# Batch-norm statistics of a fusion layer gathered block by block within the recurrence before it

## The chip, the cores and the metric
The kernel is a two-layer decoder (16 batches of 128 tokens, 128 features) and runs on the 8 cores of one Trainium2 chip. Every core computes the first attention and the recurrence for all 16 batches, and everything behind them for its own two batches, which come first in its order. The metric is the device time of the slowest core in microseconds (us).

## The reference
What the change touches is the second and third sub-layer:

```python
def step(W, x_t):                       # _L0_xattn_ref, lr = 1/128
    pre = jnp.einsum('boi,bi->bo', W, x_t)
    y_t = jax.nn.sigmoid(pre)
    dW = jnp.einsum('bo,bi->boi', y_t, x_t) - (y_t ** 2)[..., None] * W
    return (W + lr * dW, y_t)
...
def _gated_bottleneck(x2d, conv_w, conv_b, gamma, beta, lin_w, lin_b):   # _L0_ffn_ref, twice
    xc = jnp.einsum('ngf,gf->ng', x2d.reshape(n, g, 4), conv_w) + conv_b
    mean = jnp.mean(xc, axis=0)
    var = jnp.mean((xc - mean) ** 2, axis=0)
    xn = (xc - mean) * jax.lax.rsqrt(var + BN_EPS) * gamma + beta
    xa = jax.nn.gelu(xn, approximate=False)
    return xa @ lin_w.T + lin_b
...
x = _layernorm(x + _L0_xattn_ref(x, ctx_1024), axis=-1)
x = _layernorm(x + _L0_ffn_ref(x, ...), axis=-1)
```

The recurrence goes over the 128 tokens. The batch norm of the fusion layer takes its mean and variance over all 16 x 128 normalised tokens, for 2 x 32 groups of 4 features (the G2 = 64 group products xc). From these come gated scores per token; the 32 best of each token are kept.

## The kernel before, in words
Stages follow each other with a barrier of all engines (L77 to L79). The order within a stage is written out by hand: each engine has its own program, with semaphore waits.

**Recurrence (`recurrence`, L545).** The 128 tokens are taken in NBLK = 16 blocks of C = 8, for all batches at once. In a block VectorE and ScalarE take eight steps in turn: VectorE's scan (L1023) gives the next token's product, ScalarE the sigmoid (L950) and its square (L955), VectorE the decays (L1015), GpSimd the products with the block's grams (L789). The last decay of a block is followed by t0 (L996) and by TensorE's transpose of the coefficients (L859); ScalarE copies it (L945), TensorE multiplies (L863, L864), and the first sigmoid of the next block can start (L1005, L950). After that copy ScalarE also writes the block's outputs to YT (`keep_y`, L930). GpSimd masks the next grams after the last step (`mask`, L771) and makes U (L797), which TensorE transposes (L869).
TensorE's work beside the steps depends on the block. In an even block (j == 0): U's transpose, a product (L878), the grams of the two next blocks (`grams`, L833), then 8 clock-keeping products of 128 columns for each of steps 4 to 7 (`beside_steps`, L139), each after that step's sigmoid. In an odd block: products with all earlier blocks, two passes for each batch (L840, L841, L904), and L908; then nothing until the next block. In the last block: clock keeping for all eight steps. Float32 products run in two passes, each with its own weight load. ScalarE keeps the next grams at the end of a block (`keep_gram`, L925).

**Fusion stage (start of `own_batches`, L1077).** In four quads of batches: TensorE transposes the outputs (L1216), VectorE adds x (L1519) and takes statistics (L1522, L1525), GpSimd the power to -0.5 (L1159), VectorE and ScalarE normalise (L1501, L1393), TensorE transposes (L1236), ScalarE copies (L1387), TensorE makes the group products (`xc`, L1210), VectorE their statistics (L1545, L1547). Then small steps to scale and bias (L1549 to L1560), the gelu (L1404), and TensorE's scores (L1255), from which on only the own two batches are computed. Clock-keeping products (L139) lie between.

## Time and profile before
| | us |
|---|---|
| median of 3 runs (lowest, highest) | 537.1 (536.45, 537.74) |
| the profiled execution's own time | 538.94 |
| its span, slowest core (core 2) | 537.1 |
| spans of the 8 cores | 530.8 to 537.1 |
| granted TensorE clock of core 2, mean | 0.863 |
| recurrence, first sigmoid to fusion stage | 262.4 to 402.4 |
| fusion stage to its score product L1255 | 402.4 to 420.9 |

Times in the rows are counted from the start of the span. PE is TensorE, PEld its weight loads, DVE VectorE, ACT ScalarE, POOL GpSimd, SP the queue of transfers. In brackets stands how long the engine was idle before an instruction and what released it. The granted clock is a share of 2.4 GHz: 1.0 or 0.5. A row of busy time by stretch holds the stretch and its length, the busy time of PE, PEld, DVE, ACT and POOL with their counts, the mean granted clock, the share of the DMA engines and GB/s.

### The profile page before, as it was taken

Reading aid. Unit: us, or ns where it says so; the run is one execution under the profiler, and the core shown is the slowest. Engines: PE = TensorE matmul, PEld = TensorE weight load, DVE = VectorE, ACT = ScalarE, POOL = GpSimd, SP = SyncE. Lnnn points to the kernel's source line nnn. Section 1 sums busy time; section 2 is a strip of 40 time slices with the busy share of each in tenths; the row PEclk is TensorE's granted clock in tenths of the full one; section 3 lists DMA queues with packets and bytes.
Section 4 is the critical chain, followed back from the end, with each engine's and each line's share of the span. In section 5 each row is a group of like instructions: output and inputs, shape, how many; then the busy total and the mean of one; then the engine's idle time right before and its main releaser. Section 6 shows DMA issues by size and latency. Waiting matters only on the chain. (4 is left out here: it accounts for less than half of the span.)

```text
span 537.1 us, 10272 instructions; the slowest of 8 cores (530.8 to 537.1 us)
## 1 busy us (share of the span) xinstructions
PE 450.2 (84%) x2459; PEld 350.0 (65%) x2459; DVE 392.9 (73%) x1950; ACT 384.1 (72%) x1392; POOL 170.4 (32%) x260
## 2 busy tenths in 40 slices
PE   4989999999999999986338777786678399798995
PEld 2767888888888888756126655675474247375894
DVE  1699888999999989756378787787858765353764
ACT  2599999999999999942266666666654649392762
POOL 0135334433443333423233434433313229000000
PEclk7899999999999999997657667776659769897998
DMA  8670000000000000024301231214000000000000
GB/s 182 211 239 0 2 1 2 1 2 0 2 0 2 0 2 0 2 82 179 122 6 51 86 89 50 84 46 129 2 1 1 1 0 2 0 2 1 0 1 11
DMA packets 9380, 21.43 MB, mean 40 GB/s; under 512 B 2508, under 2 KB 5384, under 8 KB 8808
## 3 DMA queue, kind: packets, MB, share of 16 engines
q1 hardware_dynamic: 9176, 20.25, 12.5%
q10 hardware_dynamic: 144, 0.52, 0.3%
q8 instruction: 20, 0.33, 0.3%
q14 instruction: 40, 0.33, 0.2%
HBM read 19.79 MB, written 0.19 MB: 37 GB/s over the span
## 5 line engine op out<-in xcount | busy, mean ns | idle before, releaser
L245 POOL TENSOR_TENSOR a_P<-a_P,a_rl 128x512 f32<-128x512 f32 x64 | 66.7, 1042 | 123.7 <-DVE a_rl L495 123.7
L404 ACT ACTIVATE a_P<-a_E,a_least 128x128 f32<-128x128 f32 x256 | 100.0, 398 | 0.0
L502 DVE CUSTOM_DVE_ANT_0 a_E<-a_sp,causal 128x128 f32<-128x128 f32 x256 | 57.9, 282 | 0.5 <-PE a_sp L146 0.5
L950 ACT ACTIVATE rec_YC<-rec_PN 128x32 f32<-128x32 f32 x128 | 29.8, 233 | 35.0 <-DVE rec_PN L1023 17.5
L454 DVE TENSOR_TENSOR a_ZL<-a_zp,a_ZH 128x512 fp32r<-128x512 f32 x57 | 39.5, 692 | 17.9 <-ACT a_ZH L390 16.0
L404 ACT ACTIVATION_READ_ACCUMULATOR a_P<-a_E,a_least 128x1 f32 x256 | 49.8, 194 | 0.0
L789 POOL TENSOR_TENSOR rec_gt<-rec_GW,rec_YC 128x80 f32<-128x80 f32 (+2 forms) x90 | 31.5, 350 | 53.3 <-ACT rec_YC L950 51.5
L521 DVE TENSOR_TENSOR a_PTL<-a_tp,a_PTH 128x512 fp32r<-128x512 f32 x64 | 43.6, 681 | 3.2 <-ACT a_PTH L430 3.0
L533 DVE TENSOR_TENSOR a_OL<-a_op,a_OH 128x512 fp32r<-128x512 f32 x64 | 43.5, 680 | 1.0 <-ACT a_OH L436 1.0
L436 ACT CAST a_OH<-a_op 128x512 fp32r<-128x512 f32 x64 | 37.9, 592 | 5.9 <-PE a_op L146 3.0
L339 PE MATMUL a_tp<-ident,a_P 128*128 128x128 f32 x256 | 38.4, 272 | 0.7 <-POOL a_P L245 0.7
L430 ACT CAST a_PTH<-a_tp 128x512 fp32r<-128x512 f32 x64 | 37.9, 593 | 0.4 <-PE a_tp L339 0.3
L339 PEld LDWEIGHTS a_tp<-ident,a_P 128*128 128x128 f32 x256 | 31.7, 141 | 9.3 <-POOL a_P L245 1.5
L1015 DVE SCALAR_TENSOR_TENSOR rec_CF<-rec_sq,rec_CF 128x16 f32<-128x16 f32 (+7 forms) x128 | 31.2, 244 | 7.2 <-ACT rec_sq L955 7.1
L390 ACT CAST a_ZH<-a_zp 128x512 fp32r<-128x512 f32 x57 | 33.6, 589 | 2.2 <-PE a_zp L146 2.1
L1023 DVE TENSOR_TENSOR_SCAN rec_PN<-rec_YC,rec_W 128x64 f32<-128x64 f32 x112 | 31.3, 280 | 3.7 <-ACT rec_YC L950 1.8
L955 ACT ACTIVATE rec_sq<-rec_YC 128x16 f32<-128x16 f32 x128 | 29.4, 230 | 4.2
L139 PEld LDWEIGHTS rec_np<-still 128*128 128x128 bf16 x288 | 27.3, 135 | 7.8 <-DVE rec_W L1065 5.8
L144 PE MATMUL a_op<-a_PTH,a_XSH 128*128 128x512 f32 x64 | 30.8, 481 | 0.7 <-DVE a_PTL L521 0.6
L139 PE MATMUL rec_np<-still 128*128 128x128 bf16 x288 | 28.1, 287 | 1.8 <-DVE rec_W L1046 1.0
L1159 POOL TENSOR_TENSOR rstd<-rstd,half 128x4 f32<-128x4 f32 (+1 forms) x8 | 7.1, 890 | 67.2 <-DVE rstd L1616 56.1
L144 PE MATMUL a_zp<-a_XH,a_MH 128*128 128x512 f32 x57 | 22.7, 398 | 4.6 <-DVE a_ML L448 3.8
(335 smaller groups left out, 1325.9 us busy)
## 6 DMA issues: line engine op xcount, KB each, us to landing
rec_GW<-gstore SPq DMA_DIRECT2D x15, 512.0 KB, 3.8
DWT<-in_dwT SPq DMA_DIRECT2D x1, 1664.0 KB, 9.7
GP<-in_gpT SPq DMA_DIRECT2D x1, 1664.0 KB, 9.7
UP<-in_upT SPq DMA_DIRECT2D x1, 1664.0 KB, 13.2
CTXT<-in_ctxT SPq DMA_DIRECT2D x1, 1024.0 KB, 8.6
XT<-in_xT SPq DMA_DIRECT2D x1, 768.0 KB, 9.6
rec_UT<-rec_uTk SPq DMA_DIRECT2D x12, 64.0 KB
CTXT<-in_wk ACTq DMA_DIRECT2D x1, 512.0 KB, 6.5
```

The source lines that it names most:

```text
L139: nc.tensor.matmul(bank_ap, still[:, 0:P], still[:, 0:columns], start=True, stop=True)
L144: nc.tensor.matmul(out_ap, lh, rh, start=start, stop=False)
L245: nc.gpsimd.tensor_tensor(Pb[:, n % 3], Pb[:, n % 3], rl[:, n % 2, :].unsqueeze(2).to_broadcast([P, HU, S]), ALU.mult).then_inc(pn_ready, 1)
L339: ins = nc.tensor.transpose(tp[n % 2][:, h, :], Pb[:, n % 3, h, :], ident[:])
L390: nc.scalar.copy(ZH[:, m // 4 % 2, m % 4], z_bank(m)[:]).then_inc(zh_ready, 1)
L404: ins = nc.scalar.activation(Pb[:, n % 3, h, :], Eb[:, n % 2, h, :], ACT.Exp, scale=-1.0, bias=least[:, n % 2, h:h + 1], accum_out=total[: ...
L430: nc.scalar.copy(PTH[:, n % 2], tp[n % 2][:]).then_inc(pth_ready, 1)
L436: nc.scalar.copy(OH[:, n // 4 % 2, :, n % 4, :], op[n % 2][:]).then_inc(oh_ready, 1)
L454: nc.vector.tensor_tensor(ZL[:, m // 4 % 2, m % 4], z_bank(m)[:], ZH[:, m // 4 % 2, m % 4].bitcast(F32), ALU.subtract).then_inc(zl_ready, 1)
L502: ins = nc.vector.tensor_tensor_reduce(Eb[:, n % 2, h, :], sp[n % 2][:, h, :], nmask[:], 1.0, MOST, ALU.add, ALU.min, accum_out=least[:, n ...
L521: nc.vector.tensor_tensor(PTL[:, n % 2], tp[n % 2][:], PTH[:, n % 2].bitcast(F32), ALU.subtract).then_inc(ptl_ready, 1)
L533: nc.vector.tensor_tensor(OL[:, n // 4 % 2, :, n % 4, :], op[n % 2][:], OH[:, n // 4 % 2, :, n % 4, :].bitcast(F32), ALU.subtract).then_in ...
```

## The change
The statistics of the batch norm are computed without normalising the other 14 batches. With v = y + x, the group product of the normalised token is (W'v) / sd, where W' is the group matrix less its mean over the features. In each block TensorE multiplies the block's v by W' and by a column of 1/128 (the token's mean), and v squared by that column (`group_products`, two blocks after the block itself). GpSimd makes v instead of ScalarE's copy. For every four blocks, GpSimd computes the tokens' 1/sd and 1/var, and `group_sums` lets TensorE sum the products weighted by them. The fusion stage does the last two blocks' products and the last four blocks' sums itself, and normalises only the own two batches. Two decays whose results nothing reads are left out, and the last block's clock keeping starts at step 4. The core of the diff (lines removed from the fusion stage's programs are left out):

```diff
+            nc.gpsimd.tensor_tensor(WC[:, G * v:G * v + G], groups[:], convw[:, v:v + 1].to_broadcast([P, G]), ALU.mult)
...
+gp0_rest = gp[0][:, 3, :]
+terms, term_sums = gp0_rest[:, 0:G2 + 2], gp0_rest[0:G2, G2 + 8:G2 + 8 + 2 * (NBLK // 4 - 1)].rearrange("p (m i) -> p m i", m=2)
...
+        if k % 4 == 2 and k > 2:
+            i = (k - 6) // 4
+            four = slice(4 * i, 4 * i + 4)
+            pool.wait_ge(terms_kept, 4 * i + 4)
+            nc.gpsimd.tensor_tensor(mm[:], UU[:, four, 1], UU[:, four, 1], ALU.mult).then_inc(mm_ready, 1)
+            nc.gpsimd.tensor_scalar(vv[:], UU[:, four, 0], EPS, None, ALU.add).then_inc(vv_ready, 1)
+            pool.wait_ge(mm_ready, i + 1)
+            pool.wait_ge(vv_ready, i + 1)
+            nc.gpsimd.tensor_tensor(vv[:], vv[:], mm[:], ALU.subtract).then_inc(vr_ready, 1)
+            pool.wait_ge(vr_ready, i + 1)
+            nc.gpsimd.tensor_tensor(RR[:, four, 0], vv[:], half[:, 0:4], ALU.pow).then_inc(rr_ready, 1)
+            pool.wait_ge(rr_ready, 2 * i + 1)
+            nc.gpsimd.tensor_tensor(RR[:, four, 1], RR[:, four, 0], RR[:, four, 0], ALU.mult).then_inc(rr_ready, 1)
+        if k:
+            pool.wait_ge(y_ready, C * k + C)
+            before = slice(C * k - C, C * k)
+            nc.gpsimd.tensor_tensor(YT[:, before, :], fresh(1 - j, slice(0, C)), XTt[:, before, :], ALU.add).then_inc(sum_ready, 1)
...
+    nc.tensor.matmul(terms[:, 0:G2], ident[:], WC[:], start=True, stop=False)
+    nc.tensor.matmul(terms[:, 0:G2], minus[:], WC[:], start=False, stop=True).then_inc(wcx_ready, 1)
+    def group_products(m):
+        need(pe, terms_kept, m)
+        if m == 0:
+            pe.wait_ge(wcx_kept, 1)
+            pe.wait_ge(gram_kept, 3)
+        pe.wait_ge(sum_ready, m + 1)
+        nc.tensor.matmul(terms[:, 1:], YT[:, C * m:C * m + C, :].rearrange("p t b -> p (t b)"), WCX[:], start=True, stop=True)
+        pe.wait_ge(sumsq_ready, m + 1)
+        nc.tensor.matmul(terms[:, 0:1], SQT[:, m % 2], WCX[:, 0:1], start=True, stop=True).then_inc(terms_ready, 1)
+    def group_sums(i):
+        pe.wait_ge(rr_ready, 2 * i + 2)
+        pe.wait_ge(terms_squared, 4 * i + 4)
+        for v in range(2):
+            for m in range(4 * i, 4 * i + 4):
+                ins = nc.tensor.matmul(term_sums[:, v, i:i + 1], U2[:, m] if v else UU[:, m, 2:], RR[:, m, v:v + 1],
+                                       start=(m == 4 * i), stop=(m == 4 * i + 3))
+        ins.then_inc(parts_ready, 1)
...
+                need(pe, terms_kept, k - 2)
                 grams(k + 2, 0)
+            if k >= 2:
+                group_products(k - 2)
...
         if k == NBLK - 1:
+            group_products(k - 2)
+            group_sums(2)
             pe.wait_ge(rest_ready, RESTS * k + 1)
-            beside_steps(k, range(0, C))
+            beside_steps(k, range(4, C))
             return
...
+        if k >= 3:
+            group_products(k - 2)
+        if k % 4 == 3 and k > 3:
+            group_sums((k - 7) // 4)
...
-    def keep_y(k):
-        act.wait_ge(y_ready, C * k + C)
-        nc.scalar.copy(YT[:, C * k:C * k + C, :], fresh(k % 2, slice(0, C))).then_inc(yt_ready, 1)
+    def square_sums(m):
+        act.wait_ge(sum_ready, m + 1)
+        need(act, terms_ready, m - 1)
+        nc.scalar.activation(SQT[:, m % 2], YT[:, C * m:C * m + C, :].rearrange("p t b -> p (t b)"), ACT.Square).then_inc(sumsq_ready, 1)
+    def keep_terms(m):
+        act.wait_ge(terms_ready, m + 1)
+        nc.scalar.copy(UU[:, m], terms).then_inc(terms_kept, 1)
+    def square_terms(m):
+        act.wait_ge(terms_kept, m + 1)
+        nc.scalar.activation(U2[:, m], UU[:, m, 2:], ACT.Square).then_inc(terms_squared, 1)
...
-            keep_y(k - 1)
+            if k >= 2:
+                square_sums(k - 2)
+            if k >= 3:
+                square_terms(k - 3)
...
+                act.wait_ge(wcx_ready, 1)
+                nc.scalar.copy(WCX[:, 1:], terms[:, 0:G2]).then_inc(wcx_kept, 1)
                 keep_gram(0)
...
+        need(act, terms_ready, k - 1)
+        if k % 4 == 3 and k > 3:
+            act.wait_ge(parts_ready, (k - 7) // 4 + 1)
         if k < NBLK - 1:
             keep_gram(k + 1)
             keep_next(k + 1, 1 - j)
+        if k >= 2:
+            keep_terms(k - 2)
...
-    keep_y(NBLK - 1)
+    square_terms(NBLK - 3)
+    act.wait_ge(parts_ready, NBLK // 4 - 1)
+    nc.scalar.copy(sums[:], term_sums)
...
-            if s:
+            if s and not (k == NBLK - 1 and s >= C - 2):
...
+    last = slice(S - C, S)
+    nc.vector.tensor_tensor(YT[:, last, :], fresh(1, slice(0, C)), XTt[:, last, :], ALU.add)
...
-    for q in range(quads):
-        pool.wait_ge(l1["var"], q + 1)
-        power(l1, slice(4 * q, 4 * q + 4))
+    pool.wait_ge(l1["var"], 1)
+    power(l1, TOK)
+    pool.wait_ge(g["bn"], 2)
+    nc.gpsimd.tensor_tensor(RR[:, LAST, 0], vv[:], half[:, 0:4], ALU.pow).then_inc(g["rr"], 1)
...
+        ins = nc.tensor.transpose(bank[5][:, b, :], YT[:, :, b], ident[:])
+    ins.then_inc(l1["yt"], 1)
+    for m_ in range(2):
+        block_of = YT[:, S - (2 - m_) * C:S - (1 - m_) * C, :].rearrange("p t b -> p (t b)")
+        nc.tensor.matmul(bank[3][:, m_, 1:G2 + 2], block_of, WCX[:], start=True, stop=True)
+    pe.wait_ge(g["sq"], 1)
+    for m_ in range(2):
+        ins = nc.tensor.matmul(bank[3][:, m_, 0:1], SQO[:, m_], WCX[:, 0:1], start=True, stop=True)
+    ins.then_inc(g["up"], 1)
+    for b in range(OWN):
+        pe.wait_ge(l1["x"], b + 1)
+        ins = nc.tensor.transpose(bank[0][:, b, :], X[:, b, :], ident[:])
+    ins.then_inc(l1["t"], 1)
+    pe.wait_ge(g["rr"], 1)
+    pe.wait_ge(g["uu"], 2)
+    for v in range(2):
+        if v == 1:
+            pe.wait_ge(g["rq"], 1)
+        for k in range(NBLK - 4, NBLK):
+            ins = nc.tensor.matmul(bank[4][0:G2, 0, v:v + 1], U2[:, k] if v else UU[:, k, 2:], RR[:, k, v:v + 1],
+                                   start=(k == NBLK - 4), stop=(k == NBLK - 1))
+    ins.then_inc(g["sum"], 1)
+    pe.wait_ge(l1["xt"], 1)
+    nc.tensor.matmul(bank[2][0:G2, TOK, :], WC[:], XT[:, TOK, :], start=True, stop=True).then_inc(g["xc"], 1)
+    for b in range(OWN):
+        ins = nc.tensor.matmul(bank[6][:, b, :], XT[:, b, :], ffw[:], start=True, stop=True)
+    ins.then_inc(g["full"], 1)
...
+    nc.scalar.activation(SQO[:], YT[:, S - 2 * C:S, :].rearrange("p (m t) b -> p m (t b)", m=2), ACT.Square).then_inc(g["sq"], 1)
+    act.wait_ge(g["up"], 1)
+    nc.scalar.copy(UU[:, NBLK - 2:], bank[3][:, 0:2, 0:G2 + 2]).then_inc(g["uu"], 1)
+    nc.scalar.activation(U2[:, NBLK - 2:], bank[3][:, 0:2, 2:G2 + 2], ACT.Square).then_inc(g["uu"], 1)
+    act.wait_ge(l1["t"], 1)
+    nc.scalar.copy(XT[:, TOK, :], bank[0][:, TOK, :]).then_inc(l1["xt"], 1)
+    act.wait_ge(g["xc"], 1)
...
+    dve.wait_ge(l1["yt"], 1)
+    for b in range(OWN):
+        nc.vector.bn_stats(stats[:, b, :], bank[5][:, b, :]).then_inc(l1["st"], 1)
+    for b in range(OWN):
+        dve.wait_ge(l1["st"], b + 1)
+        nc.vector.bn_aggr(moments[:, b, :], stats[:, b, :]).then_inc(l1["stats"], 1)
+    dve.wait_ge(l1["stats"], OWN)
+    nc.vector.tensor_scalar(rstd[:, TOK], moments[:, TOK, 1], EPS, None, ALU.add).then_inc(l1["var"], 1)
+    dve.wait_ge(g["uu"], 1)
+    nc.vector.tensor_tensor(mm[:], UU[:, LAST, 1], UU[:, LAST, 1], ALU.mult).then_inc(g["bn"], 1)
+    dve.wait_ge(g["bn"], 1)
+    nc.vector.scalar_tensor_tensor(vv[:], UU[:, LAST, 0], EPS, mm[:], ALU.add, ALU.subtract).then_inc(g["bn"], 1)
+    nc.vector.tensor_reduce(part[:], sums[:], AX.X, ALU.add).then_inc(g["bn"], 1)
+    dve.wait_ge(g["bn"], 3)
+    nc.vector.tensor_scalar(part[:], part[:], 1.0 / (B * S), None, ALU.mult).then_inc(g["bn"], 1)
+    dve.wait_ge(l1["rstd"], 1)
+    for b in range(OWN):
+        nc.vector.tensor_scalar(X[:, b, :], bank[5][:, b, :], moments[:, b, 0:1], rstd[:, b:b + 1],
+                                ALU.subtract, ALU.mult).then_inc(l1["x"], 1)
+    dve.wait_ge(g["rr"], 1)
+    nc.vector.tensor_tensor(RR[:, LAST, 1], RR[:, LAST, 0], RR[:, LAST, 0], ALU.mult).then_inc(g["rq"], 1)
+    dve.wait_ge(g["sum"], 1)
+    dve.wait_ge(g["bn"], 4)
+    nc.vector.scalar_tensor_tensor(bag[:], bank[4][0:G2, 0, 0:2], 1.0 / (B * S), part[:], ALU.mult, ALU.add).then_inc(g["bn"], 1)
+    dve.wait_ge(g["bn"], 5)
+    nc.vector.scalar_tensor_tensor(nvar[:], bag[:, 0:1], bag[:, 0:1], bag[:, 1:2], ALU.mult, ALU.subtract).then_inc(g["bn"], 1)
+    dve.wait_ge(g["bn"], 6)
+    nc.vector.tensor_scalar(brs[:], nvar[:], -1.0, EPS, ALU.mult, ALU.add).then_inc(g["ve"], 1)
```

## Rows read from the trace of the kernel before

**Rows 1.** Busy time by stretch: even block, odd block, fusion stage.
```profile
296.50:305.10 8.60, 6.98 (x38) 5.41 (x39) 6.68 (x45) 5.88 (x31) 3.53 (x8) 0.52 0.32 106
305.10:313.50 8.40, 6.02 (x52) 5.05 (x48) 6.63 (x44) 5.67 (x29) 3.26 (x8) 0.89 0.16 36
402.40:420.90 18.50, 15.60 (x72) 8.09 (x72) 14.43 (x68) 8.61 (x19) 5.76 (x10) 1.00 0.01 1
```

**Rows 2.** Chain that ended last, fusion stage: start us, us, what.
```profile
403.55 0.61 DVE RES L1519
...
418.11 0.64 PE own_bank L1243 x4
...
420.91 1.15 PE own_bank L1255 x4
```

**Rows 3.** Timeline, fusion stage: start us, us, engine, line, operation, idle time before.
```profile
402.43 1.28 ACT L1382 ACT_TABLE_LOAD   x1 [2.47 <-PEq L79]
...
402.47 1.14 PE L1216 MATMUL own_bank<-ident,YT 128*128 128x128 f32 x8 [1.51 <-PEq L79]
...
403.73 0.20 ACT L1382 ACTIVATE warm<-half 128x1 f32<-128x1 f32 x1
...
405.62 1.01 POOL L1159 TENSOR_TENSOR rstd<-rstd,half 128x4 f32<-128x4 f32 x1 [7.43 <-DVE rstd L1527]
...
411.97 1.07 PE L1210 MATMUL own_bank<-XT,own_WC 128*64 128x512 f32 x2
...
414.59 0.19 PEld L1210 LDWEIGHTS own_bank<-XT,own_WC 128*64 128x64 f32 x2 [0.17 <-issue]
...
419.16 0.14 DVE L1549 TENSOR_SCALAR own_brs<-own_bag 64x1 f32<-64x1 f32 x1
...
435.13 0.71 POOL L1159 TENSOR_TENSOR rstd<-rstd,half 128x2 f32<-128x2 f32 x1 [11.93 <-DVE rstd L1616]
```

**Rows 4.** Timeline of TensorE, recurrence blocks 4 (even) and 5 (odd).
```profile
300.50 2.32 PE L833 MATMUL rec_gp<-XTt 128*128 128x256 f32 x4
302.62 2.99 PE L139 MATMUL rec_np<-still 128*128 128x128 bf16 x32
305.44 0.28 PE L859 MATMUL rec_ctp<-ident,rec_CF 128*128 128x128 f32 x1
...
307.44 3.20 PE L904 MATMUL rec_rp<-rec_GF,rec_UT 128*128 128x16 f32 x28
310.48 1.09 PE L908 MATMUL rec_rp<-rec_gm,rec_uTk 128*128 128x256 f32 x2
313.56 0.47 PE L859 MATMUL rec_ctp<-ident,rec_CF 128*128 128x128 f32 x1 [2.00 <-DVE rec_CF L1015]
```

**Rows 5.** Timeline of ScalarE, block 0.
```profile
263.63 0.48 ACT L925 COPY rec_graw<-rec_gp 128x384 f32<-128x384 f32 x1
...
266.04 0.23 ACT L950 ACTIVATE rec_YC<-rec_PN 128x32 f32<-128x32 f32 x1 [1.93 <-DVE rec_PN L1023]
```

**Rows 6.** Timeline of TensorE on core 5, within an odd block.
```profile
289.81 3.15 PE L904 MATMUL rec_rp<-rec_GF,rec_UT 128*128 128x16 f32 x14
```

**Rows 7.** Groups by form, GpSimd, 260 to 438: busy us, mean ns, idle before.
```profile
L797 POOL TENSOR_TENSOR rec_U<-rec_CF,rec_RA 128x128 f32<-128x128 f32 x14 | 6.4, 460 | 0.0
...
L1173 POOL TENSOR_TENSOR own_bqu<-umask,colb 128x4 f32<-128x4 f32 x1 | 0.2, 196 | 0.0
```

**Rows 8.** Timeline, end of the recurrence: TensorE's last group.
```profile
399.26 1.70 PE L139 MATMUL rec_np<-still 128*128 128x128 bf16 x18
```

**Rows 9.** Timeline, block 4: decays of VectorE, a product of GpSimd beside one.
```profile
303.00 0.23 DVE L1015 SCALAR_TENSOR_TENSOR rec_CF<-rec_sq,rec_CF 128x80 f32<-128x80 f32 x1
...
303.04 0.28 POOL L789 TENSOR_TENSOR rec_gt<-rec_GW,rec_YC 128x16 f32<-128x16 f32 x1 [0.41 <-ACT rec_YC L950]
...
304.05 0.26 DVE L1015 SCALAR_TENSOR_TENSOR rec_CF<-rec_sq,rec_CF 128x112 f32<-128x112 f32 x1
```

119 lines of the change are left out of this document (30 added, 89 removed).

## The prediction

> **What bounds the kernel now.** I read the page first, then the busy time by stretch, the chain of waits, the timeline of each engine, and the groups by form. The kernel is a row of stages with a barrier between them, so a change is worth what it takes off the chain of its own stage. Two stages are touched. The fusion stage starts at 402.4 on the slowest core and its score product (L1255) starts at 420.9. These 18.5 us are bound neither by one engine nor by a transfer: TensorE is counted busy 15.6 us, VectorE 14.4, ScalarE 8.6 and DMA 0.01 of its share [rows 1]. The chain runs over VectorE's adds and statistics for 16 batches, then over TensorE's group products, and reaches L1255 at 420.91 [rows 2]. The recurrence before it is a strict chain of 16 blocks of some 8.5 us. The reader is to see in its stretches that TensorE runs at a granted clock of 0.52 in an even block and 0.89 in an odd one [rows 1], and in its timeline that this matters: after an even block, the transpose that opens the next block (L859, 305.44) starts when the last of 32 clock-keeping products has gone; after an odd block L859 has been preceded by 2.00 us of idle TensorE [rows 4].
>
> **Fusion stage, what goes.** Of 16 batches 14 are no longer added, measured, normalised, transposed and multiplied. T is the start of the stage, 402.43. L1255 now starts at T + 18.5.
>
> **Fusion stage, what is left**, in its new order:
> - TensorE: two transposes (1.14 for eight, so 0.3), then the products of two blocks, 4 passes, and of their squares, 4 passes. A pass with 128 columns of weights and few moving ones takes 0.114 at full clock (3.20 for 28), 0.225 at half (3.15 for 14) [rows 3, 4, 6]. That gives T + 1.3.
> - ScalarE copies the result, VectorE makes two small instructions of 0.15 (as L1549 [rows 3]): T + 2.1. Beside it GpSimd raises the own two batches to the power, 0.71, from about T + 1.6 to T + 2.3. Then comes the power over four token rows, 1.01 [rows 3]: T + 3.4.
> - 16 passes with 64 columns of weights and one moving column. Two weight loads of that width took 0.19 [rows 3], so 0.1 a pass: T + 5.1. At half clock it would be 1.6 more.
> - Two more small VectorE instructions, 0.3, then from L1549 on as before, 420.91 less 419.16, or 1.75: T + 7.2 [rows 2, 3]. The product with the own batches' XT (L1210 took 1.07 for two of twice the width, so 0.3) and its copy end before this. ScalarE's table load of 1.28 lies in the gap and ends near T + 3.4.
> With 0.4 for handovers and a short stretch at half clock I put L1255 at T + 7.7, so the stage gains 10.8 us; bounds 8.5 and 11.3. What follows L1255 works on two batches already and stays.
>
> At this load a rule can be weighed. Row: the load starts at 402.43 and the function it is for at 403.73, 1.3 later [rows 3]. The Trainium skill, ScalarE: Activation LUTs, What ACT_TABLE_LOAD costs, puts a switch at 1.28 us plus a drain of 1.38. By the row the copies after it are done near T + 4.6, by the page near T + 6.0; the sum would grow by 0.3 at most, as the bias of the gelu is due at T + 6.6 anyway. I go by the row.
>
> **Recurrence, what comes.** Removed are ScalarE's copy into YT, the last two decays, and four of eight steps of clock keeping in the last block. Added, in block order:
> - Block 0. ScalarE now waits for four more passes of TensorE and copies the weights (0.2) before it keeps the first grams at 263.63, and GpSimd's first mask and VectorE wait behind that: sigmoid L950 at 266.04 had already waited 1.93 [rows 5]. Four passes are 0.46 to 0.9: plus 0.8.
> - Even blocks 2 to 12. The four passes of group products are put between the grams (L833, 2.32) and the clock keeping (32 products, 2.99). TensorE has no pause from 300.50 to L859 [rows 4], so nothing covers them: 4 x 0.225 = 0.9 at half clock, 0.46 at full, six times: 2.8 to 5.4. Against this stands that the clock rises in the midst of this work, at a time not tied to the block (on core 5 some far products of an odd block ran at 0.225 a pass [rows 6]): when a block comes later, more of its queue falls behind the rise and runs twice as fast. So a delay in one pair of blocks is partly won back in the next. I count 1.5 for all six. Block 14 has a pause there and costs 0.1.
> - Odd blocks. The same four passes go behind L908, where TensorE idled 2.00 us [rows 4]: nothing, as long as the clock is up in the odd block. In blocks 7 and 11 also 16 passes with 64 columns of weights, at half clock (L859 after it ran in 0.47 where 305.44 took 0.28): 0.65 of 0.225 by the ratio of the loads, 2.3 in all. 0.9 + 2.3 less the 2.0 of pause is 1.2 of L859's start, and ScalarE waits for the same passes before it keeps the next grams: 1.2 each, 2.4 for two; bounds 0 (full clock: 0.46 + 1.6) and 3.5. Half of it I expect to be won back as above: 1.2. In block 15 they end before the clock keeping and cost nothing.
> - GpSimd. The sum of a block is one instruction of 128x128, 0.46, and lies after the last sigmoid and before the mask, where GpSimd waits anyway. In blocks 6, 10, 14 comes a chain of five: four of 0.20 and a power of 1.01, some 2.2 with handovers, against 1.1 of pause [rows 3, 7]. The mask is needed a block later; only U comes 0.8 late and TensorE reads it behind the first far products. 0.3 for all.
> - ScalarE. Square and square of terms replace a copy of 0.4 before the first sigmoid, and the copy of terms sits before the next transpose is ready. Hidden; without that cover 0.2 a block, 3.
> - Tail. TensorE's clock keeping ended at 400.96 and held the barrier [rows 8]; with 32 instead of 64, paced by the sigmoids, it ends 0.5 earlier: minus 0.5, bounds 0 and 1.
> Sum of the recurrence: 0.8 + 1.5 + 0.1 + 1.2 + 0.3 - 0.5 = +3.4; without any winning back 0.8 + 5.4 + 0.1 + 2.4 + 0.3 = +9.0, with a clock that stays up +1.0 less 0.5.
>
> The sum of GpSimd runs beside VectorE's last decay, which is on the path. Rows: a decay of 80 elements took 0.23 with a GpSimd product beside it, one of 112 took 0.26 with none [rows 9]; the slope is that of the elements. The Trainium skill, GPSIMD Engine Reference, Specifications, says that GpSimd's SBUF interfaces are shared with VectorE and contend with instructions of two SBUF inputs, as the decay is. By the rule the change would pay here in every block; the trace does not agree, and I count nothing.
>
> **Sum.** -10.8 + 3.4 = -7.4. The profiled execution took 538.94 (a span of 537.1 and 1.84 around it), so it would take 531.5; the median of the runs, 537.1, lies 1.84 below that execution, so the runs would give 529.7.
>
> **The rivals.**
> - Nothing is won back in the recurrence. For it: TensorE has no pause in even blocks. Against: the rise is not tied to the block, as another core shows whose far products ran partly at half clock [rows 6]. -10.8 + 9.0 - 0.5 = -2.3: 534.8.
> - The additions are hidden: more work keeps the clock up, so group products and sums cost half and fit the pause. -10.8 + 0.5: 526.8. For it: less idle time on TensorE per block. Against: the block's long row of far products did not keep it up.
> - The fusion stage is worth less: its products run at half clock from the start, since only half of the clock keeping precedes it. Gain 8.5, not 10.8: 532.0.
> - GpSimd's sum and the decay do contend: the two overlap by about 0.3 in 14 blocks, 4.2 more: 533.9. Against it speak rows 9.
> - Slower: the odd blocks lose the high clock. The 32 far products (L904) are then 0.225 a pass (3.15 for 14 [rows 6]), 7.2 instead of 3.6; they start 2.3 after the last decay (307.44 less 305.1), L908 takes 1.1 and the group products 0.9, so TensorE ends near 11 us in a block of 8.5. Six such blocks grow by 2.5 each, 15: -10.8 + 0.8 + 0.1 + 0.3 - 0.5 + 15 = +4.9, so 542.0. It decides once the rise comes later than the first half of the odd block; on the profiled core it came before L859 (0.28 [rows 4]). For it speaks the 0.9 of work that is put ahead of the clock keeping.
> - That it doesn't do what it says can't be here: the 14 batches are gone from the code of the stage.
>
> **Chances.** Forecast 529.7: 48%. Nothing won back 17%, hidden 15%, half clock in fusion 8%, contention 5%, slower 7%. The likeliest one's own range is 527.5 to 532; the range of 8 in 10 reaches to the hidden case and to nothing won back: 525.8 to 535. About 0.2% can be told from no change here, 1.1 us: faster 0.91, same 0.03, slower 0.06.
>
> **What would show it.** L1255 starting 7 to 9 us after the stage's first instruction; the stage's start 3 to 4 us later; the transpose after even blocks 0.3 to 1 later against the decay before it, and the sigmoid of blocks 8 and 12 about 1 later. In block 0 the gram copy behind a weights copy. Wrong would be: an L859 successor delayed by over 1 us in every block, a load of a table ahead of the first Square, or decays longer than 0.29.

## The result and the profile after

| | before | after |
|---|---|---|
| median of 19 runs each, us | 537.74 | 535.89 |
| the profiled execution's own time, us | 538.94 | 537.02 |
| its span and slowest core | 537.1, core 2 | 535.2, core 1 |

The change makes the kernel 0.4% faster: the ratio is 0.9958, with a 95% interval of 0.9944 to 0.9973. That is 2.2 us, where 7.4 were forecast; 535.9 also lies above the range of 525.8 to 535. The direction was right and the size wrong. The ratio leaves out one run of the kernel after, of 555.4 us, in which one die ran at a lower clock (0.79 to 0.82); the two medians of the table differ by 1.9 us.

Where the time went is read from stage times of the two profiled executions, each on its slowest core. The recurrence is counted from its first to its last sigmoid, the tail from there to VectorE's first instruction of the fusion stage, the fusion stage up to its score product, the selection from there to the first attention product, and the rest to the end.

| us | before | after | difference | forecast |
|---|---|---|---|---|
| up to the first sigmoid | 262.41 | 263.38 | +1.0 | 0 |
| recurrence | 136.63 | 140.93 | +4.3 | +3.9 |
| tail | 3.45 | 3.40 | -0.05 | -0.5 |
| fusion stage | 18.42 | 9.64 | -8.8 | -10.8 |
| selection | 18.90 | 19.46 | +0.6 | 0 |
| the rest | 97.35 | 98.42 | +1.1 | 0 |

The first line is put down to the spread of the cores and not to the change: the first sigmoid lies between 257.5 and 262.4 on the eight cores before, and between 257.7 and 263.4 after. (The median of the eight is 259.5 before, and 258.7 to 261.0 in the kernel after and all the runs below.) The busy time by stretch of the kernel after, core 1, in the columns of [rows 1]: block 4, block 5, the fusion stage, the selection and the rest.

```profile
300.30:308.90 8.60, 7.44 (x48) 6.17 (x48) 6.76 (x44) 5.46 (x30) 4.06 (x11) 0.58 0.21 72
308.90:317.60 8.70, 6.52 (x46) 5.74 (x46) 6.76 (x44) 6.29 (x33) 3.53 (x9) 0.82 0.21 63
407.65:417.30 9.65, 5.03 (x40) 3.94 (x40) 7.04 (x24) 3.81 (x9) 5.38 (x10) 0.80 0.00 0
417.35:436.80 19.45, 11.75 (x34) 6.42 (x34) 13.43 (x70) 11.76 (x30) 0.71 (x1) 0.58 0.01 1
436.85:535.20 98.35, 86.41 (x501) 63.61 (x501) 51.73 (x267) 54.93 (x150) 18.55 (x18) 0.92 0.01 2
```

The same view of the kernel before, for the two stretches that [rows 1] does not hold, selection and rest:

```profile
420.91:439.80 18.89, 11.19 (x34) 6.04 (x34) 13.42 (x70) 11.75 (x30) 3.00 (x4) 0.64 0.00 0
439.85:537.10 97.25, 85.81 (x501) 64.59 (x501) 51.53 (x267) 54.74 (x150) 18.59 (x18) 0.91 0.01 2
```

Two things are to be seen. In the fusion stage TensorE is busy for 5.0 of 9.6 us but VectorE for 7.0, with 24 instructions; in the kernel before 68 instructions took 14.4 [rows 1], 0.21 each, and now it is 0.29 each. So some of the 24 may be very long. And behind the stage the same instructions (34, then 501 on TensorE) take longer, although the change does not touch them. In the selection the mean granted clock is 0.58 instead of 0.64. In the rest the mean does not tell it (0.92 against 0.91); where the clock is at half does. Counted from the first attention product, the two kernels run alike for 21 us. Then the kernel after is at half clock for 10.2 us and the kernel before for 3.4, and the former falls 1.9 us behind; around 50 us it is the other way (3.4 against 10.2), and 0.9 comes back.

The timeline shows the long instruction. After, core 1, in the columns of [rows 3]:

```profile
411.19 0.36 ACT L1478 COPY own_V2S<-own_bank 128x256 f32<-128x256 f32 x1
...
412.58 0.14 DVE L1623 TENSOR_SCALAR own_brs<-own_nvar 64x1 f32<-64x1 f32 x1
...
412.80 0.54 POOL L1260 TENSOR_TENSOR own_brs<-own_brs,own_bhalf 64x1 f32<-64x1 f32 x1 [1.89 <-DVE own_brs L1623]
...
413.38 3.13 DVE L1633 TENSOR_TENSOR own_bsc<-own_brs,chan 64x1 f32<-64x1 f32 x1 [0.20 <-POOL own_brs L1260]
...
413.63 0.19 POOL L1266 TENSOR_TENSOR own_bqu<-umask,colb 128x4 f32<-128x4 f32 x1
413.79 2.03 POOL L1269 TENSOR_TENSOR own_KX<-own_K2S,jmask 128x512 f32<-128x512 f32 x2
415.78 0.71 POOL L1271 TENSOR_TENSOR own_VA<-own_V2S,bv 128x256 f32<-128x256 f32 x1
416.44 0.20 DVE L1634 SCALAR_TENSOR_TENSOR own_bbi<-own_bgd,own_brs,chan 64x1 f32<-64x1 f32 x1
416.74 0.56 ACT L1485 ACTIVATE own_XA<-own_bank,own_bbi,own_bsc 64x256 f32<-64x256 f32 x1 [4.91 <-DVE own_bbi L1634]
```

A product of 64x1 elements starts at 413.38 and is done at 416.51, when GpSimd has finished bqu, two KX and VA. The same timeline of the kernel before:

```profile
419.96 0.15 DVE L1559 TENSOR_TENSOR own_bsc<-own_brs,chan 64x1 f32<-64x1 f32 x1 [0.20 <-POOL own_brs L1167]
...
420.05 0.36 ACT L1401 COPY own_V2S<-own_bank 128x256 f32<-128x256 f32 x1
420.22 0.20 POOL L1173 TENSOR_TENSOR own_bqu<-umask,colb 128x4 f32<-128x4 f32 x1
...
420.49 2.04 POOL L1176 TENSOR_TENSOR own_KX<-own_K2S,jmask 128x512 f32<-128x512 f32 x2
```

KX waits in the program for ScalarE's copies K2S and V2S. In the kernel before the second of them, V2S, ended at 420.41, 0.3 after bsc, so that KX could not begin before bsc was done. In the kernel after V2S ended at 411.55, 1.8 ahead of bsc: nothing holds KX back there. That this wait is what spared bsc is read from these lines; e17 below puts such a wait back. In the chain of waits from 407 to 418 us bsc alone is 28.5%.

### The profile page after: what moved, and what is told of

It is laid out like the page before. It is cut to its first block and busy times, and to the rows that moved or that the text cites. A ratio compares the mean times of both kernels' runs of the same rounds, so it can differ in the third digit from the quotient of the medians.

```text
span 535.2 us, 10406 instructions; the slowest of 8 cores (529.6 to 535.2 us)
## 1 busy us (share of the span) xinstructions
PE 451.8 (84%) x2503; PEld 359.8 (67%) x2503; DVE 387.0 (72%) x1905; ACT 381.8 (71%) x1411; POOL 180.7 (34%) x292
## 5 line engine op out<-in xcount | busy, mean ns | idle before, releaser
L1106 DVE SCALAR_TENSOR_TENSOR rec_CF<-rec_sq,rec_CF 128x16 f32<-128x16 f32 (+3 forms) x126 | 31.8, 253 | 6.8 <-ACT rec_sq L1036 6.6
L1106 DVE SCALAR_TENSOR_TENSOR rec_W<-rec_sq,rec_W 128x16 f32<-128x16 f32 (+4 forms) x176 | 26.1, 183 | 0.1
L144 PE MATMUL a_sp<-a_ZH,a_XH 128*128 128x512 f32 x64 | 25.3, 395 | 0.7 <-DVE a_ZL L454 0.7
L1037 ACT COPY rec_CF<-rec_YC 128x16 f32<-128x16 f32 x128 | 25.9, 202 | 0.0
L1250 POOL TENSOR_TENSOR rstd<-rstd,half 128x2 f32<-128x2 f32 x5 | 3.5, 703 | 66.0 <-DVE rstd L1690 61.9
```

The lines of the kernel that those rows point to most:

```text
L144: nc.tensor.matmul(out_ap, lh, rh, start=start, stop=False)
L1106: decay = lambda to, src, m: nc.vector.scalar_tensor_tensor(to, square.to_broadcast([P, m, B]), 1.0, src, ALU.subtract, ALU.mult, reverse0 ...
```

## The experiments

All kernels are the kernel after with the edit named, and each is timed beside runs of the kernel before. To compare stages, the medians over the 8 cores of one profiled execution are used (in brackets the lowest and highest core, where they differ by over 0.3):

| us | recurrence | tail | fusion | selection | rest | ratio to before (95%) |
|---|---|---|---|---|---|---|
| before | 136.7 [135.3-137.9] | 3.45 | 18.42 | 18.90 | 97.35 | 1 |
| after | 140.8 [138.3-141.2] | 3.40 | 9.65 | 19.45 | 98.41 | 0.9958 (.9944-.9973) |
| e1 GpSimd waits | 140.0 [138.9-141.1] | 3.40 | 6.67 [6.66-8.54] | 19.33 | 98.43 [97.3-100.5] | 0.9898 (.9850-.9945) |
| e2 scalars | 140.5 [139.1-141.6] | 3.41 | 6.77 [6.77-7.69] | 19.33 | 100.4 [98.5-100.5] | 0.9918 (.9888-.9947) |
| e17 only KX waits | 140.3 [138.8-141.0] | 3.40 | 6.67 [6.66-8.54] | 19.33 | 98.4 [97.3-100.5] | 0.9934 (.9913-.9954) |
| e3 sum earlier | 139.1 [137.7-140.0] | 3.40 | 11.53 [9.65-11.53] | 19.33 | 100.3 [98.4-100.4] | 0.9984 (.9970-.9998) |
| e4 weights later | 139.3 [138.7-139.8] | 3.40 | 9.65 [9.64-11.53] | 19.45 | 98.4 [98.4-100.5] | 0.9967 (.9933-1.000) |
| e5 sums in even blocks | 149.7 [148.8-151.4] | 3.40 | 10.6 [9.65-11.53] | 19.46 | 97.6 [97.4-99.4] | 1.0149 (1.0115-1.0182) |
| e9 the same, no keeping there | 142.7 [142.1-144.5] | 3.40 | 9.65 | 19.45 | 98.41 | 1.0008 (.9995-1.002) |
| e11 keeping from step 6 | 138.8 [138.1-140.2] | 3.41 | 11.53 [9.66-11.53] | 19.33 | 99.3 [97.3-100.4] | 0.9962 (.9946-.9978) |
| e13 half sums | 136.7 [136.0-138.1] | 3.27 | 10.57 | 19.33 | 99.30 | 0.9925 (.9905-.9945) |
| e6 last step unkept | 140.7 [138.7-141.0] | 2.67 | 11.53 | 19.33 | 99.9 [97.3-99.9] | 0.9991 (.9969-1.0014) |
| e10 kept earlier | 140.7 [138.8-141.0] | 2.66 | 11.53 [11.2-11.5] | 19.33 | 99.9 [98.4-99.9] | 0.9977 (.9958-.9995) |
| e7 keeping in fusion | 140.6 [138.3-141.6] | 3.40 | 9.65 [9.65-11.53] | 19.33 [18.4-19.3] | 98.4 [97.6-98.4] | 0.9930 (.9904-.9956) |
| e8 four edits, first try | 149.2 [140.1-150.1] | 3.40 | 6.67 [6.66-8.55] | 19.37 [19.3-19.8] | 98.4 [97.3-98.4] | 1.0040 (1.0022-1.0059) |
| e12 five edits | 137.9 [137.4-139.2] | 2.67 | 9.2 [8.6-9.5] | 19.8 [19.0-20.7] | 98.4 | 0.9895 (.9862-.9929) |
| e14 four edits | 135.4 [134.8-137.8] | 3.30 | 7.59 [7.58-8.54] | 19.8 [19.3-19.8] | 97.4 [97.4-100.4] | 0.9828 (.9801-.9854) |
| e15 and kept throughout | 135.6 [134.8-136.6] | 2.67 | 6.67 | 19.33 | 100.4 | 0.9827 (.9808-.9846) |
| e16 e14, keeping later | 136.1 [134.6-136.7] | 3.36 | 7.59 [6.67-8.54] | 19.8 [19.3-19.9] | 97.3 [97.3-100.4] | 0.9819 (.9795-.9843) |
| e18 e15, keeping behind | 136.3 [134.8-136.8] | 2.67 | 6.67 [6.66-7.71] | 19.33 [19.3-19.8] | 99.2 [99.2-102.9] | 0.9824 (.9802-.9846) |

### What held the product in the fusion stage: e1, e2, e17

```diff
 pool.wait_ge(w1_landed, W1_LANDED)
+pool.wait_ge(g["bi"], 2)                       # e1
 nc.gpsimd.tensor_tensor(bqu[:], ...)
 pool.wait_ge(c["kept"], 2)
+pool.wait_ge(g["bi"], 2)                       # e17, here alone
 ... KX ...
-nc.vector.tensor_tensor(bsc[:], brs[:], chan[:, 1:2], ALU.mult)                             # e2
+nc.vector.tensor_scalar(bsc[:], brs[:], chan[:, 1:2], None, ALU.mult)
-nc.vector.scalar_tensor_tensor(bbi[:], bgd[:], brs[:], chan[:, 2:3], ALU.mult, ALU.add)
+nc.vector.tensor_scalar(bbi[:], bgd[:], brs[:], chan[:, 2:3], ALU.mult, ALU.add)
```

> Edit: in the fusion stage GpSimd waits, ahead of its products bqu, KX and VA, until the scale and the bias of the norm (bsc, bbi) are made; nothing else differs. Theory A (VectorE's 64x1 product bsc, two operands in SBUF, was held for 3.13 us because GpSimd's tensor operations ran beside it): bsc takes 0.15 to 0.2 us again, the stage from its first VectorE instruction to the score product takes 6.4 to 6.9 us instead of 9.65 on every core, and the execution is 2.5 to 3.5 us shorter than that of the changed kernel (ratio to the kernel before about 0.990). Theory B (bsc was recorded long because it waited for its operand, the 64x1 power on GpSimd, or for TensorE): bsc stays near 3 us, the stage near 9.6 us, ratio near 0.996. A third way (the time freed is lost behind it, since the table load of ScalarE or the clock is late next): bsc short, but the whole no more than 1 us shorter.

> Edit: the scale and the bias of the norm are made by VectorE from one tensor and one or two per-partition scalars (bsc = brs times the scalar weight; bbi = bgd times the scalar brs plus the scalar bias) where they had two tensor operands; GpSimd's products run beside them as in the changed kernel. Theory A1 (only an instruction that reads two tensors from SBUF is held while GpSimd works): both take under 0.2 us, the stage up to the score product 6.4 to 6.9 us instead of 9.65, ratio about 0.990. Theory A2 (any VectorE instruction is held while GpSimd's operation runs): bsc stays at about 3 us, stage 9.65 us, ratio 0.996. Between them (held to the end of one GpSimd operation only): bsc 1 to 2 us, stage 7.5 to 8.7 us.

Timeline of e1, core 1:

```profile
408.60 0.15 DVE L1634 TENSOR_TENSOR own_bsc<-own_brs,chan 64x1 f32<-64x1 f32 x1 [0.20 <-POOL own_brs L1260]
...
409.19 2.04 POOL L1270 TENSOR_TENSOR own_KX<-own_K2S,jmask 128x512 f32<-128x512 f32 x2
```

Timeline of e2, core 1:

```profile
411.40 0.20 DVE L1633 TENSOR_SCALAR own_bsc<-own_brs,chan 64x1 f32<-64x1 f32 x1 [0.20 <-POOL own_brs L1260]
...
411.54 0.26 DVE L1634 TENSOR_SCALAR own_bbi<-own_bgd,own_brs,chan 64x1 f32<-64x1 f32 x1
411.66 0.19 POOL L1266 TENSOR_TENSOR own_bqu<-umask,colb 128x4 f32<-128x4 f32 x1
411.81 2.03 POOL L1269 TENSOR_TENSOR own_KX<-own_K2S,jmask 128x512 f32<-128x512 f32 x2
```

Both are as theory A (and A1) had it. With GpSimd kept away bsc takes 0.15 and the stage 6.67. With GpSimd running as before, but the product written with one tensor and one scalar for each partition, it takes 0.20 and the stage 6.77. So it is neither a wait for the operand nor GpSimd's being busy as such: it is GpSimd's tensor operations together with a VectorE instruction that reads two tensors. (e2 rewrote both bsc and the instruction behind it.)

> Edit: GpSimd waits for scale and bias ahead of KX alone; bqu (0.19 us) still follows the two small memsets directly, as in the kernel before. Theory A (the held product waits for the run of GpSimd operations with KX in it): bsc takes 0.15 us as in the kernel before, the stage up to the score product 6.66 us (8.5 where its clock is low). Theory B (any GpSimd operation on two tensors that is close behind holds it until GpSimd is idle): bsc ends with bqu, 0.45 us after its start, and the stage takes 6.9 to 7.0 us.

Timeline of e17, core 3:

```profile
412.35 0.15 DVE L1634 TENSOR_TENSOR own_bsc<-own_brs,chan 64x1 f32<-64x1 f32 x1 [0.20 <-POOL own_brs L1260]
...
412.61 0.20 POOL L1266 TENSOR_TENSOR own_bqu<-umask,colb 128x4 f32<-128x4 f32 x1
...
412.78 2.04 POOL L1270 TENSOR_TENSOR own_KX<-own_K2S,jmask 128x512 f32<-128x512 f32 x2
```

Theory A: bsc at 0.15 us on all eight cores with bqu at its old place. The stage takes 6.67 on six cores, 8.54 on the two whose clock was at half there. KX has to be in GpSimd's run of operations; bqu is not enough. The whole times of e1 and e17 can't be told apart (their intervals overlap). On record KX begins 0.43 us behind bsc here and 0.41 in the kernel after, where bsc took 3.13 or 3.14 on every core. So the times of the records do not tell the two cases apart; whether KX has to wait until bsc is done does. It stays open how bsc, whose record begins first, comes to lose to KX.

### Block 0 and the sum beside the last decay: e4, e3

```diff
-# ahead of the first block: terms = WC minus its mean, two products        (e4)
+# in block 0, behind grams(2, 0)
-# ScalarE, block 0, second step: copy WCX, then keep_gram(0)
+# ScalarE, block 1: copy WCX behind the copy of the transposed coefficients
-pool.wait_ge(y_ready, C * k + C)                                           (e3)
+pool.wait_ge(y_ready, C * k + C - 1)
 nc.gpsimd.tensor_tensor(YT[:, before, :], fresh(1 - j, ...), XTt[...], ALU.add)
```

> Edit: the two products that put the centred group weights into PSUM (fused form of WC minus its mean) are issued by TensorE behind the near products of block 0 instead of ahead of block 0's ScalarE copy of the first gram, and ScalarE copies them in block 1, behind its copy of the transposed coefficients. Theory (queue wait): block 0 is 0.86 us shorter on the cores at half clock (11.16 to 10.29, as in the kernel before) and 0.28 on core 4 (10.56 to 10.28), blocks 1 and 2 unchanged within 0.1, the execution 0.8 us shorter. Rival: the products are late next in block 1 or 2 (their wait only moves), and the sum of blocks 0 to 2 stays within 0.2 us of the changed kernel's 29.2 us on core 1.

Timeline of ScalarE of the kernel after, block 0, which answers to [rows 5]:

```profile
265.36 0.21 ACT L1045 COPY WCX<-rec_gp 128x64 f32<-128x64 f32 x1 [0.77 <-PE rec_gp L881]
265.47 0.49 ACT L992 COPY rec_graw<-rec_gp 128x384 f32<-128x384 f32 x1
...
267.88 0.23 ACT L1031 ACTIVATE rec_YC<-rec_PN 128x32 f32<-128x32 f32 x1 [1.93 <-DVE rec_PN L1114]
```

ScalarE waits 0.77 us for the weights' product, and the copy of the first grams stands behind it. In e4 block 0 took 10.28 or 10.29 on all cores (10.56 to 11.16 after) and blocks 1 and 2 did not grow (8.83 to 8.85, 8.27 to 9.27): the theory, 0.8 to 0.9 on six cores. As a whole e4 can't be told from the kernel after (0.9967 against 0.9958): on three cores the fusion stage took 11.53, and on two of them blocks 7, 8 and 10 grew by 0.2 to 1.0.

> Edit: GpSimd makes the sum y + x of the block before one step earlier (after the seventh step's sigmoid of a block instead of the eighth), so that it no longer runs beside VectorE's last decay of the block. Theory (contention): the last decay of a block goes from 0.38 back to 0.29 us in the 11 blocks where it was long, the interval from the last sigmoid to the next block's product t0 from 1.00 to 0.91, the recurrence 1.0 us shorter over 11 blocks (140.9 to about 139.9), the execution by about 0.9. Rival: the 0.51 us of the sum now meet the seventh step's decay and scan, which are on the path as well, and the 0.1 only moves: recurrence 140.7 to 141.2, ratio as the changed kernel's 0.996.

Timeline of VectorE and GpSimd at the end of block 4, kernel after, core 1:

```profile
307.29 0.51 POOL L825 TENSOR_TENSOR YT<-rec_YC,XTt 128x128 f32<-128x128 f32 x1 [1.16 <-ACT rec_YC L1031]
...
307.56 0.39 DVE L1106 SCALAR_TENSOR_TENSOR rec_CF<-rec_sq,rec_CF 128x128 f32<-128x128 f32 x1 [0.44 <-ACT rec_sq L1036]
```

The same of e3, core 1:

```profile
303.32 0.51 POOL L825 TENSOR_TENSOR YT<-rec_YC,XTt 128x128 f32<-128x128 f32 x1 [0.45 <-ACT rec_YC L1031]
...
303.60 0.36 DVE L1106 SCALAR_TENSOR_TENSOR rec_CF<-rec_sq,rec_CF 128x112 f32<-128x112 f32 x1
...
304.30 0.29 DVE L1106 SCALAR_TENSOR_TENSOR rec_CF<-rec_sq,rec_CF 128x128 f32<-128x128 f32 x1 [0.34 <-ACT rec_sq L1036]
```

The 0.1 us moves to the decay of 128x112 (0.36; 0.26 with nothing beside it [rows 9]), but there VectorE waits 0.34 for the last sigmoid's square afterwards, so it costs nothing. The interval from the last sigmoid to t0 was 0.91 in every block. Block 5 went from 8.66 to 8.56 on all cores, block 8 from 8.45 to 8.35, the recurrence from 140.8 to 139.1 (more than the 1.0 expected, since block 12 was at 8.2 on six cores, where it had been 9.1 to 9.45; block 14 took 0.7 of that back). The theory holds; but as a whole e3 was no faster than the kernel after. On 6 of 8 cores the clock at the start of the fusion stage was at half; the stage took 1.9 more there, and the rest 2 more. That is a loss of another kind, taken up below.

### The backlog of the clock keeping: e11, e5, e9, e13

TensorE in block 2 of the kernel after, core 1:

```profile
285.45 2.32 PE L868 MATMUL rec_gp<-XTt 128*128 128x256 f32 x4
287.57 0.53 PE L890 MATMUL rec_gp<-WCX,YT 128*128 128x65 f32 x2
287.89 0.53 PE L892 MATMUL rec_gp<-WCX,rec_SQT 128*128 128x1 f32 x2
288.28 3.00 PE L139 MATMUL rec_np<-still 128*128 128x128 bf16 x32
291.12 0.28 PE L917 MATMUL rec_ctp<-ident,rec_CF 128*128 128x128 f32 x1
```

The group products delay the clock keeping by 0.7 us, from 4.19 to 4.90 behind the block's first sigmoid, and with it the transpose L917, from 7.06 to 7.74 (core 1 of both kernels): the 32 keeping products are always 32, however late they start. This was the prediction's mechanism. e11 takes 8 of them away, e5 and e9 move the group sums out of blocks 7 and 11 into 8 and 12, e13 moves them in halves into pauses:

```diff
-beside_steps(k, range(4, C))                    # even blocks
+beside_steps(k, range(5, C))                    # e11
-if k % 4 == 3 and k > 3: group_sums((k - 7) // 4)
+if k % 4 == 0 and k > 4: group_sums((k - 8) // 4)   # e5, behind the group products; e9: and no beside_steps there
+if k >= 8 (even): group_sums((k - 8) // 4, one half)  # e13, behind transpose_u, ahead of the wait for its copy
```

> Edit: in the even blocks TensorE keeps the clock from the sixth step (24 products) instead of the fifth (32). In the changed kernel the clock keeping of block 2 starts 4.90 us after the block's first sigmoid, behind the group products, and 4.19 in the kernel before, and the transpose of the coefficients behind it comes at 7.74 against 7.06. Theory (the products' cost in the even blocks is this backlog): block 2 goes from 9.2 to 8.5 us on cores at half clock, block 4 from 8.8 to 8.4, block 12 from 9.4 to 8.6, blocks at full clock are unchanged (8.2), the recurrence is 138 to 139 us on all cores instead of 138.3 to 141.2. Rival (the 8 products keep the clock up elsewhere): blocks 2 and 4 shorter, but the full-clock stretches of 6.8 us become shorter or go, and blocks 6, 8, 10 and 12 grow by 0.3 to 0.9 each: recurrence 141 or more.

Block 2 took 8.27 or 8.28 on five cores and 8.46 to 8.95 on three, where five had been over 9.0. But on two of these three block 3 (9.25, 8.93) or 5 (9.31) lost it again, block 14 took 8.8 to 9.1 instead of 8.2, and the fusion stage took 11.53 on six cores and 10.57 on one. The backlog is shown, and so is the rival's point: the keeping is not free to leave out. As a whole e11 can't be told from the kernel after (0.9962 against 0.9958).

> Edit: TensorE makes the group sums of blocks 0 to 3 and 4 to 7 (16 products of one column each) in blocks 8 and 12, behind the group products and ahead of that block's clock keeping, where the changed kernel makes them at the end of its work of blocks 7 and 11; ScalarE's wait for them moves with them. Theory (in an odd block they stand in TensorE's queue ahead of the next block's transpose of the coefficients, and their wait for GpSimd's power chain with them): block 7 goes from 9.26 to 8.5 to 8.7 us, block 11 from 9.6 to 10.1 to 8.8 to 9.1, blocks 8 and 12 unchanged within 0.2, the recurrence about 1.5 us shorter. Rival (what delays blocks 7 and 11 is GpSimd, whose five operations on the norms come ahead of its sum, mask and coefficient product in blocks 6 and 10, or it is the lower clock): blocks 7 and 11 stay over 9.1 and 9.5.

TensorE of e5 in block 8, core 1:

```profile
339.53 0.99 PE L900 MATMUL rec_gp<-RR,X 128*64 128x1 f32 x8
340.46 3.60 PE L139 MATMUL rec_np<-still 128*128 128x128 bf16 x32
343.84 0.42 PE L917 MATMUL rec_ctp<-ident,rec_CF 128*128 128x128 f32 x1
```

Blocks 7 and 11 are 8.66 and 8.86, as the theory had it, but block 8 is 12.0 and block 9 is 11.2. The sums push the keeping back, and the transpose to 10.1 us after the block's first sigmoid. The keeping was all there, but it began 6.8 us into the block instead of 4.9, and the clock did not rise in block 8 at all. I had counted on slack in even blocks that is not there: 1.5 us shorter was expected, and it was 8.9 longer.

> Edit: as the run with the group sums in blocks 8 and 12, and these two blocks have no clock keeping. In that run the 32 clock-keeping products (0.107 us each at half clock, 3.4 us) stood behind the sums in TensorE's queue, ended 10.16 us after the block's first sigmoid and held the transpose of the coefficients that the next block needs, so that blocks 8 and 9 took 12.0 and 11.2 us. Theory (queue of the clock keeping): without them the transpose comes at 6.8 to 7.2 us, block 8 takes 8.4 to 8.8, block 9 8.7 to 8.9, block 7 stays at 8.66 and block 11 at 8.87; the recurrence is 139 us or less against 148.8 to 151.4. Rival (the two blocks need the clock that the keeping brings): block 9, 10 or 13 is over 9.5 us at half clock and the recurrence is over 141.

TensorE of e9 in block 9, core 1:

```profile
342.94 5.99 PE L969 MATMUL rec_rp<-rec_GF,rec_UT 128*128 128x16 f32 x28
348.77 1.20 PE L973 MATMUL rec_rp<-rec_gm,rec_uTk 128*128 128x256 f32 x2
```

Block 8 is mended (8.86), block 9 is not (11.18): the rival. Its 28 far products take 5.99 us, where [rows 4] have 3.20 for the same 28. The granted clock of this core was half from 328.2 to 358.9, over both blocks, whereas over block 5 of the kernel after its mean is 0.82. In the kernel after the clock rises 5.1 us into block 8 on this core, and the far products of block 9 meet it at full for their first 3.5 us; in e5 and e9 it does not rise until block 10. On one core of e8 (core 1), with the sums and the keeping in block 8 as in e5, it did rise there, and block 9 took 8.56. So whether the far products are slow hangs on the rise in the block before. That the missing keeping is what stopped the rise in e9 is argued: e9 has the sums in block 8 too, and no run leaves the keeping out without them. This is the prediction's slower rival (far products at half clock cost 2.5 us a block), made real twice.

> Edit: the 16 products of each group sum are made in two halves of 8 (0.9 us each at half clock), in blocks 8 and 10 for the first group and 12 and 14 for the second, at the block's start behind the transpose of U, where TensorE otherwise waits 1.2 us for the copy of it; blocks 7 and 11 have none. Theory (the sums stand in TensorE's queue ahead of the next block's transpose): block 7 goes from 9.26 to 8.66, block 11 from 9.6 to 10.1 to about 8.85 us, and blocks 8, 10, 12 and 14 stay as in the changed kernel within 0.2, since the halves fit into the pause; recurrence 1.5 to 1.8 us shorter, 136.8 to 139.5. Rival: the halves delay the products of the even blocks by more than the pause, the clock keeping moves back and the blocks 8 to 14 grow by 0.3 or more each, so that the recurrence is as long as before.

TensorE of e13 in block 8, core 5:

```profile
335.58 1.01 PE L900 MATMUL rec_gp<-RR,RES 128*64 128x1 f32 x8
336.77 0.76 PE L940 MATMUL rec_rp<-rec_gm,rec_uTk 128*128 128x128 f32 x2 [0.18 <-ACT rec_uTk L1044]
```

The 8 passes of a half lie in the pause ahead of L940, and of its 1.1 us only 0.18 is left. The theory holds: block 7 took 8.65 (9.25 after), block 11 8.85 (9.7 to 10.1), block 10 grew by 0.2. But block 12 took 8.3 where the kernel after has 9.1 to 9.45, and block 13 8.97 instead of up to 9.36, so that the recurrence is 4.1 shorter where 1.5 to 1.8 were expected. Block 12 even has 8 passes more than in the kernel after. But block 11 is no longer 1 us late, and the clock rises 5.3 us into block 12 (core 1), where it rose 7.7 into it in the kernel after and 6.2 in the kernel before (core 2). The sums cost twice. As a whole e13 gained 1.8 us and not 4.1 (0.9925 against 0.9958): the fusion stage took 10.57 and the rest 99.3 on all cores, 0.9 more each.

### The tail and the clock at the stage's start: e6, e10, e7

```diff
-beside_steps(k, range(4, C))                    # last block
+beside_steps(k, range(4, C - 1))                # e6;  e10: range(1, C - 1)
+keep_clock(bank[1][:], 4)                       # e7, behind the full product
+keep_clock(bank[1][:], 30)                      # e7, behind the score product
```

> Edit: TensorE's clock keeping in the last block of the recurrence leaves out its last step (24 products instead of 32). Theory (the backlog of the clock keeping holds the barrier): the time from the last sigmoid to the next stage's first VectorE instruction goes from 3.40 to about 2.6 us on every core. Rival 1 (the barrier waits for VectorE's last sum or for something of fixed length): it stays at 3.4. Rival 2 (the 8 products are what brings the clock up at the stage's start): the tail is shorter, but the stage up to the score product takes 11.5 instead of 9.65 on all cores, as on the cores whose clock stays low there, and the execution is 1 us longer.

TensorE of e6 at the barrier, core 0:

```profile
397.02 2.72 PE L139 MATMUL rec_np<-still 128*128 128x128 bf16 x24 [2.68 <-DVE rec_W L1156]
401.45 0.66 PE L1299 MATMUL own_bank<-ident,YT 128*128 128x128 f32 x2 [1.71 <-PEq L79]
```

The same of the kernel after, core 1:

```profile
402.51 3.57 PE L139 MATMUL rec_np<-still 128*128 128x128 bf16 x32 [2.69 <-DVE rec_W L1156]
407.68 0.46 PE L1299 MATMUL own_bank<-ident,YT 128*128 128x128 f32 x2 [1.60 <-PEq L79]
```

The tail is 0.74 shorter on every core, so the clock keeping holds the barrier; but the stage then runs at half clock (L1299 0.66 against 0.46) and takes 11.53 on all cores. Theory and rival 2 are both right, and together the edit costs 1.1 us up to the score product. The rest took 99.9 instead of 98.4 on six cores; by the ratios the whole is 1.8 us longer, with intervals that just overlap. Busy time by stretch of e6, fusion stage, core 0; the mean clock is 0.50, where the kernel after had 0.80:

```profile
401.47:413.00 11.53, 8.39 (x41) 6.83 (x41) 7.12 (x24) 3.87 (x10) 5.41 (x10) 0.50 0.00 0
```

> Edit: in the last block of the recurrence the clock keeping runs at the second to the seventh step (48 products) instead of the fifth to the eighth (32). Theory (the barrier waits for TensorE's backlog, and the clock at the stage's start depends on how busy TensorE was before): the tail is 2.66 us as in the run that left the last step out, and the clock is full at the stage's start on all cores, so that the stage up to the score product stays at 9.65 us: 0.7 us less than the changed kernel on cores where that was full and 2.6 less where it was not; execution 535.0 or less. Rival 1: only the last products count, the clock is low at the start and the stage takes 11.52 on all cores as in that run. Rival 2: 48 products at half clock make the backlog longer, and the tail is 3 us or more, or the last block is over 5.8 us.

Rival 1: the full stretch came earlier, from -3.8 to -0.4 us, and the stage began at half clock. 48 products with no last step do not do what 32 with it did.

> Edit: in the fusion stage TensorE also runs 4 clock-keeping products of 512 columns between the full product and the score product, and 30 behind the score product, where it otherwise waits. Theory (what the changed kernel loses behind the score product is clock: it goes to half at +5.7 us of the stage and is full again only at +26.2): the clock is full from the stage's start to beyond the first attention, the score product's four passes take 1.15 instead of 2.1 us, from the score product to the first attention product takes 18.4 to 18.9 instead of 19.45, from there to the end about 97.4 instead of 98.4, in all 1.5 to 2 us shorter. Rival: the stretch behind is set by VectorE's selection and by ScalarE, so that the clock gives back at most 0.5; or the products stand ahead of the transposes of the selected rows and cost what they win.

The clock behind the score product was full from about +16 us instead of +26, but the selection stayed at 19.33 on six cores: it is set by VectorE's rounds. It was 18.39 only on the two cores whose score product itself ran at full clock. The rest fell to 97.6 on three cores. As a whole e7 was faster than the kernel after by 0.28% (0.9930 against 0.9958, intervals that overlap).

### Together: e8, e12, e14, e15, e16, e18

> Edit: four edits together: GpSimd waits for the norm's scale and bias ahead of bqu, KX and VA; the sum y + x one step earlier; the centred group weights made and copied later; the group sums in blocks 8 and 12. If each gives what it gave or should give by itself and they add: 3.0 us in the fusion stage, 1.0 for the sums, 0.9 in block 0, 1.5 in blocks 7 and 11, in all 6.4 us less than the changed kernel's 535.9, about 529.5 to 530.5, ratio to the kernel before 0.984. Rival: blocks' times are bound by the clock's phase and give back what block 0 and the sums gain: ratio 0.988 to 0.990, as with the fusion edit alone.

Four edits with the group sums of e5: the fusion stage gave its 3 us, and blocks 8, 9, 12 and 13 lost some 10.5 us on seven cores; on the eighth only blocks 8 and 12 grew (to 9.38 and 11.76), and the recurrence took 140.1.

> Edit: GpSimd waits for scale and bias ahead of bqu, KX and VA; the sum y + x one step earlier; the centred group weights later; the clock keeping of the last block earlier by its range of steps (48 products, none at the last step); and clock keeping behind the full product and the score product in the fusion stage. The group sums stay in blocks 7 and 11. If they add: 3.0 (fusion) + 1.0 (sums) + 0.9 (block 0) + 0.7 (tail) + 0.5 to 1.5 (clock behind the score product) = 6.1 to 7.1 us less than the changed kernel: 529 to 530, ratio to the kernel before 0.982 to 0.985. Rival (the clock's phase in block 15 or at the stage's start turns against it): 531.5 or more, with the stage up to the score product at 8.5 us on most cores.

The edits ahead of the fusion stage added up (recurrence 137.9), but its 4 keeping products, 0.43 us each at half clock, now stood ahead of a score product that no longer waited, and the 30 behind it ran into the selected rows' transposes on four cores (20.5 to 20.7). It is not told apart from e1 alone. A product that keeps the clock is hidden only as long as the wait it fills is there.

> Edit: the half sums of the run before, GpSimd's wait for scale and bias, the sum y + x one step earlier, and the centred group weights later. If they add: fusion stage 6.66 us (8.54 on cores whose clock is low there), recurrence 140.9 less 1.6, 1.0 and 0.9 = about 137.4, in all 6.0 to 6.5 us less than the changed kernel: 529.5 to 530.5, ratio to the kernel before 0.983 to 0.986. Rival (what blocks win early is lost since the clock's windows then fall otherwise on the last blocks and on the stage's start): the fusion stage at 8.5 us on most cores, 531.5 to 533, ratio 0.988 or more.

The four edits (e1, e3, e4, e13) give 530.3 us, ratio 0.9828: 1.3 points, or 7 us, below the kernel after. That is what I had expected of them together, but it is no sum of the single runs. Alone the four moved the ratio by -0.60, +0.26, +0.09 and -0.33 points, in all by -0.58; and the recurrence became 5.4 shorter, where e3, e4 and e13 alone had taken 1.7, 1.5 and 4.1 off it. What an edit gives depends on where the others leave the clock. The busy time by stretch of e14, core 1, recurrence, fusion stage, selection, rest:

```profile
261.63:396.47 134.84, 103.45 (x705) 87.69 (x705) 106.75 (x695) 93.47 (x483) 64.95 (x155) 0.69 0.19 64
399.73:407.32 7.59, 7.44 (x40) 5.63 (x40) 4.05 (x24) 3.80 (x10) 3.11 (x8) 0.60 0.00 0
407.32:427.13 19.81, 12.11 (x34) 6.54 (x35) 13.44 (x70) 11.77 (x30) 3.02 (x4) 0.55 0.00 1
427.13:524.54 97.41, 85.91 (x501) 64.76 (x501) 51.77 (x267) 54.88 (x150) 18.55 (x18) 0.93 0.01 2
```

VectorE's 24 instructions of the fusion stage take 4.05 us, where they took 7.04.

> Edit: as the four edits together, and the clock keeping of the last block runs from the second step on instead of the fifth, to the last one (56 products), which fills TensorE's pause of 3 us. Theory (the clock at the fusion stage's start hangs on TensorE being busy without a pause before it): the clock is full at the stage's start on all 8 cores, the stage takes 6.66 us everywhere, the tail stays at 3.4. Rival 1: the full stretch only comes earlier (as from -3.8 to -0.4 us in the run that ended the keeping a step earlier) and the stage starts at half clock: 8.5 us. Rival 2: the keeping lags behind the steps and the tail is 4 us or more.

The clock was full from -11.5 to +5.6 us on all eight cores, the stage 6.67 everywhere, and the tail 2.67 although 56 products were made: at full clock the keeping has no backlog. Both rivals fall. But the rest took 100.4 on all cores, 3 more than in e14, so that the whole is the same.

> Edit: as the four edits together, and blocks 2 to 10 keep the clock from the sixth step (24 products) instead of the fifth; blocks 12 and 14 from the fifth as before. Theory (backlog where the clock is at half, enough keeping where it is full): blocks 2 and 4 at 8.2 to 8.5 us on every core, blocks 6 to 14 as in the run with the four edits, recurrence 136 to 137 on all cores, 0.5 to 1 us less than that run. Rival (the shorter keeping shifts the clock's stretches, as where all even blocks had it): block 3 at 9.2 or 5 at 9.3 on some cores and the fusion stage at 8.5 us on most: 531 or more.

In the whole not told apart from e14. Block 4 was at 8.2 to 8.4 everywhere and block 2 at 8.2 to 8.65, but block 3 (9.35, 9.23), 7 (9.41), 9 (9.38) or 11 (9.42) lost it again on a core or two, and block 12 rose from 8.3 to 8.7: half the rival came true.

> Edit: the kernel with the four edits and clock keeping through the last block, and between the attention layers TensorE keeps the clock with 8 products of 512 columns instead of 4 at the end of a layer's units, and with 12 instead of 6 ahead of the transposes of its norm. Theory (the half-clock stretches of 13.7 and 10.2 us, from 46.5 and 77.3 us after the fusion stage's start, come from the pauses there): they are shorter or gone, and from the first attention product to the end takes 97.3 to 98.5 us instead of 100.4, the execution about 527. Rival: the products stand ahead of the last units' work and of the transposes, and their 0.21 to 0.43 us each are paid in full: 100.4 or more.

With more keeping between the attentions the half-clock stretch from 46.5 to 60.2 us behind the stage's start was gone on seven cores and the one from 77.3 ended at 80.7 instead of 87.5; the rest took 99.2 instead of 100.4; but 97.4 was not reached, and on the eighth core it took 102.9. Half the theory: 1.2 came back, net of what the added products cost. It is not told apart from e15 in the whole time.

## Why the prediction was wrong

Between the -7.4 forecast and the -1.9 of the profiled pair lie 5.5 us: 2.0 in the fusion stage, 1.6 behind it, 0.4 in the recurrence, 0.5 in the tail, and 1.0 ahead of the first sigmoid, put down to the spread of the cores. Two steps of the prediction failed, the line "from L1549 on as before" and "what follows L1255 stays".

- **Fusion stage, 10.8 forecast, 8.8 measured.** The term mis-sized is the line "two more small VectorE instructions, 0.3, then from L1549 on as before, 1.75". Up to brs the stage ran ahead of the forecast: T is 407.65, the group sums were done at T + 4.5 (forecast 5.1), and without the stall the score product would have started at T + 6.7, as e1 and e17 show, one microsecond before the forecast of 7.7. "As before" was the mistake: the sequence is the same on VectorE, but what GpSimd does beside it is not, since its KX had to wait for ScalarE's V2S and now does not. From L1623, the old L1549, to the score product it took 4.77 instead of 1.75: 3.0 us went there. That 8.8 lies within the term's bounds of 8.5 to 11.3 is luck; the lower bound was drawn for half clock, and the stall happens to be offset in part by the 1.0 that was gained ahead of it. The choice at the table load held: after, it ran from 409.44 and its function began at 410.73.
- **The dismissed rule.** The Trainium skill, GPSIMD Engine Reference, Specifications, has GpSimd contend with VectorE instructions of two SBUF inputs; I had weighed this against rows 9 and counted nothing. The trace agrees with the rule after all: 3.13 against 0.15 for bsc, 0.39 against 0.29 for the last decay, and no hold in e2 where VectorE reads one tensor. The fault was in the reading of rows 9: there the decay began 0.04 us ahead of GpSimd's product, and one row of a decay that came first says nothing of one that comes second, as the last decay does (307.56, the sum at 307.29). "Decays longer than 0.29" was one of the prediction's own signs of being wrong, and it came. The rival "the sum and the decay contend" put 0.3 on each of 14 blocks; 0.1 in 11 blocks came. The Trainium skill, SBUF — State Buffer, SBUF: two separate sides, says of the ports that the two engines share that whichever instruction "starts first gets the pair for the whole instruction". The trace differs in three ways, and its numbers decide. bsc was recorded 0.41 us ahead of KX and still lost. It was held until the last of four operations, bqu to VA, had ended at 416.49. And a decay with 0.24 us of the sum left to run lost only 0.1.
- **Recurrence, +3.9 forecast, +4.3 measured on the slowest core.** The size was near by luck, as parts cancel. On the two slowest cores block 0 gave +0.9, blocks 2 and 4 +1.1, 7 and 11 +1.7, 12 and 13 +1.4, block 14 -1.0 and the others +0.2. Block 0: +0.87 measured, +0.8 forecast, shown by e4. Even blocks: the backlog as described, shown by e11, up to 0.9 at half clock. Where the clock is up it costs nothing: block 2 took 8.27 instead of 8.17, and with the sum moved (e14) 8.17 again. Blocks 7 and 11: +0.7 and +0.9 to 1.3, against 1.2 each of which half was to be won back. Instead of winning back, block 12 lost 0.7 to 1.0 more, as e13 shows: a delay moves work under the rise of the clock or out from under it, and I had taken only the first. The sum beside the decay: +1.1, counted at nothing. Against it block 14 took 8.2 us where it had taken 9.2 on all cores: a gain of 1.0 that stood in no term. In the kernel before that block ran at half clock throughout, in the kernel after the clock was full from 6.0 us into it; no experiment of its own tests this. Which blocks run at full clock differs from core to core, so the eight lie between 138.3 and 141.2.
- **Tail, -0.5 forecast, -0.05 measured.** The keeping did hold the barrier (e6: 0.74 shorter without its last step), as the step said. But TensorE's last 32 products took 3.57 us and start 2.69 after the group sums, at half clock, so they end as late behind the last sigmoid as the old ones. The step took the number of products for what counts, and it is the clock they meet: in e15, at full clock, 56 products left a tail of 2.67.
- **"What follows L1255 works on two batches already and stays", +1.6 measured.** The instructions stay and their clock does not. Before, the clock was full up to +21.8 us of the stage and the score product took 1.13; after, it fell at +5.7 and the score product took 2.07 for its four passes. The rest takes between 97.3 and 100.4 in these kernels with the very same instructions, by where the half-clock stretches fall and not by their sum (17.3 us at half clock before, 16.0 after). e15 and e18 show that TensorE's work before and between the attentions moves them; a rule that says where they fall was not found.
- **The slower rival** was not the cause here: block 9 took 8.66. Its terms (2.3, 7.2, 1.1 and 0.9) come to 11.5 and not to 11; in e5 and e9 such a block took 11.18.
- **The median.** The profiled pair differs by 1.9 us and the runs, by their ratio, by 2.2.

What stays open: why the core's clock at the fusion stage's start is full in some executions and not in others of the same kernel (e3, e4: both kinds among the eight cores), and why bsc, which begins before KX, is the one that waits.

## What to carry to other kernels

When a change shortens one engine's chain, ask which instructions of the *other* engines it now meets: a wait that used to keep them apart may be what made them cheap. A fixed count of clock-keeping products is a debt in the queue: whatever is put ahead of it is paid by what stands behind it where the clock is at half, and leaving part of it out was paid in later blocks (e11), so new work belongs in a pause that the timeline shows and not in front of the keeping. And "the instructions behind the edit are unchanged" is no term of nought where the granted clock can move; it deserves a range of 1 to 3 us here.

## What the runs showed of the hardware

- A VectorE product of 64x1 elements that reads two tensors was held for 3.13 us (0.15 alone) until four GpSimd tensor operations had run; with one tensor and a scalar for each partition it took 0.20 beside the same operations. GpSimd's two memsets (0.21, 0.25) beside bsc held nothing.
- A VectorE decay of 128x128 beside a GpSimd sum of 0.51 us took 0.38 to 0.39 instead of 0.29, one of 128x112 took 0.36 instead of 0.26: a loss of 0.1, not of the 0.24 that the sum still had to run.
- 28 far products took 5.99 us at half clock and 3.20 mostly at full; a block had the latter where the clock had risen in the block before.
- The same 501 TensorE instructions behind the selection took 97.3 to 100.4 us on cores with different half-clock stretches; the time lost lay where one kernel was at half clock and the other at full (1.9 us in a stretch of 10).
